# A sandwich of dilated attention and a LoRA projection: the maximum over partitions formed by TensorE and VectorE, the order of the first steps, and the banks of the last three units

## The edit

- The maximum over partitions: TensorE transposes the column of maxima into a row, VectorE reduces the row, and TensorE spreads the result over the partitions with a matmul against a row of ones. GpSimd's all-reduce is gone.
- GpSimd makes wo_c before that maximum, ahead of the steps from LAG_Y on, and VectorE, not GpSimd, normalises the first sequence.
- wqT is centred by ScalarE from a negated first column that VectorE copies. The centring of wvT on VectorE stands wholly behind the second g_lo.
- TensorE does not wait for xT_lo in the step that has no projection; the wait stands ahead of the maximum.
- Idle transposes, of the identity onto itself: 12 before the maximum's transposition, 8 behind its spread, and 8 and 12 in the steps LAG_Y + 2 and LAG_Y + 3.
- u61 and u63 take the score banks for z, u62 the work banks, so that u61 does not wait for u60; u61's output goes to the score banks, u62's to the work banks. The last ffn banks move to the work banks.
- f_ln of the last but one sequence is made by ScalarE; VectorE forms its offset.

```diff
@@ -47,7 +46,7 @@
 LAST_LAG = LAG_TAIL + 6
 
 
-WARM_FIRST, WARM_SECOND = 11, 6
+WARM_FIRST, WARM_SECOND, WARM_MAX, WARM_SPLIT, WARM_FILL = 11, 6, 12, 8, (0, 8, 12)
 
 G_LOAD, G_STATS, G_NORM, G_CLASS, G_XT = 0, 0, 3, 4, 7
 
...
@@ -339,9 +340,9 @@
         half_of = [slice(0, DIL // 2), slice(DIL // 2, DIL)]
         work_banks = [t[:] for t in work]
         score_banks = [score[0][:, (1 + h) * 512:(2 + h) * 512] for h in range(HG)]
-        u_banks = [[score[1][:, h * 512:h * 512 + 256] for h in range(HG)], [work[h][:, 0:256] for h in range(HG)]]
+        u_banks = [[score[1][:, h * 512:h * 512 + 256] for h in range(HG)], [score[0][:, (1 + h) * 512:(1 + h) * 512 + 256] for h in range(HG)]]
         turned_hid = [score[1][:, 1024:1280], score[0][:, 0:256]]
-        ffn_banks = [score[0][:, 512:768], score[0][:, 1024:1280]]
+        ffn_banks = [work[0][:, 0:256], work[1][:, 0:256]]
 
 
         @block.sync
@@ -512,18 +513,9 @@
                     wait_batch(pool, f_ln_ready, p, 1, 1)
                     pool.tensor_tensor(x_out[:], f_ln[:], x_mid[:], ALU.add).then_inc(x_out_ready, 1)
 
-            step(0, 0)
-
-            pool.wait_ge(x_rstd_ready, 1)
-            pool.wait_ge(xn_cleared, 1)
-            for t in range(NP):
-                last = pool.tensor_scalar(xn[:, DIL + t, 1:D], x_in[0][:, t, 1:D], x_mv[:, t, 0:1], x_rstd[:, t:t + 1], ALU.subtract, ALU.mult)
-            last.then_inc(xn_ready, 1)
-            for s in range(1, LAG_Y):
+            for s in range(LAG_Y):
                 step(0, s)
 
-            pool.wait_ge(g_own_max, 1)
-            pool.partition_all_reduce(g_max[:, 1:2], g_max[:, 0:1], P, RMAX).then_inc(g_all_max, 1)
             pool.wait_ge(wo_loaded, 16)
             pool.tensor_tensor(wo_c[:], wo_sb[:], wo_sb[:, :, 0:1].to_broadcast([P, PAIRS_W, D]), ALU.subtract).then_inc(wo_ready, 1)
             for s in range(LAG_Y, LAG_STEPS):
@@ -712,7 +704,7 @@
                     project(py, 1)
                 if ps.valid(TOTAL) and tail:
                     scores_end(ps)
-                if new:
+                if new and py.valid(TOTAL):
 
                     wait_batch(pe, xT_lo_ready, p, 1, 1)
                 if tail:
@@ -754,15 +746,18 @@
                         output(pv, h)
 
 
-            for n in range(WARM_FIRST):
-                pe.transpose(work[1][:, 0:P], ident[:], ident[:])
+            def idle(n):
+
+                for _ in range(n):
+                    pe.transpose(work[1][:, 0:P], ident[:], ident[:])
+
+            idle(WARM_FIRST)
             pe.wait_ge(wq_loaded, 16)
             for c in range(PAIRS_W):
                 last = pe.transpose(score[0][:, c * P:c * P + P], wq_sb[:, c * P:c * P + P], ident[:])
                 if c % 4 == 3:
                     last.then_inc(wq_turned, 1)
-            for n in range(WARM_SECOND):
-                pe.transpose(work[1][:, 0:P], ident[:], ident[:])
+            idle(WARM_SECOND)
             pe.wait_ge(wk_loaded, 16)
             for c in range(PAIRS_W):
                 last = pe.transpose(score[1][:, c * P:c * P + P], wk_sb[:, c * P:c * P + P], ident[:])
@@ -787,6 +782,14 @@
                 if c % 4 == 3:
                     last.then_inc(wv_turned, 1)
 
+            idle(WARM_MAX)
+            pe.wait_ge(xT_lo_ready, 1)
+            pe.wait_ge(g_own_max, 1)
+            pe.transpose(work[0][0:1, 0:P], g_max[:, 0:1], ident[:]).then_inc(g_turned, 1)
+            pe.wait_ge(g_row_max, 1)
+            pe.matmul(work[0][:, P:P + 1], ones_row[:], g_max[0:1, 1:2], start=True, stop=True).then_inc(g_all_max, 1)
+            idle(WARM_SPLIT)
+
             def vo_matmuls(k):
                 first, bank = VO_BANKS[k]
                 for n in range(4):
@@ -815,14 +818,17 @@
             pe.wait_ge(vo_copied, 1)
             vo_matmuls(3)
             pe.wait_ge(y_copied, 2 * HG)
+            idle(WARM_FILL[0])
             pe.matmul(work[1][0:RANK, 0:D], ldT[:], da_sb[:], start=True, stop=True).then_inc(lora_done, 1)
 
             step(0, LAG_Y + 2)
             pe.wait_ge(y_copied, 3 * HG)
+            idle(WARM_FILL[1])
             pe.matmul(work[1][0:UDIM, 0:D], luT[:], lora_a[:], start=True, stop=True).then_inc(lora_done, 1)
 
             step(0, LAG_Y + 3)
             pe.wait_ge(y_copied, 4 * HG)
+            idle(WARM_FILL[2])
             pe.wait_ge(lora_copied, 3)
             pe.matmul(work[1][:, 0:D], lora_c[:], uaT[:], start=True, stop=False)
             pe.matmul(work[1][:, 0:D], w_sb[:], ident[:], start=False, stop=True)
@@ -836,39 +842,39 @@
                 last = pe.transpose(score[0][:, r * P:(r + 1) * P], hid[:, r, :], ident[:])
             last.then_inc(hidT_done, 1)
             wait_step(pe, p_ready, u61, 1, 1)
-            wait_step(pe, added, u60, 1, 1)
-            attend_class(u61, 0, 0)
-            wait_step(pe, u_scaled, u60, 1, 1)
-            attend_local(u61, 0, 0)
+            attend_class(u61, 0, 0, z_score)
+            attend_local(u61, 0, 0, z_score)
             shift_class(u63)
-            attend_local(u61, 1, 0)
-            attend_class(u61, 1, 0)
+            attend_local(u61, 1, 0, z_score)
             shift_local(u63)
+            attend_class(u61, 1, 0, z_score)
             wait_batch(pe, hidT_ready, b6, 1, 1)
             for r in range(DIL):
                 last = pe.matmul(score[0][:, r * P:(r + 1) * P], hidT[:, r, :], weffT[:], start=True, stop=True)
             last.then_inc(ffn_done, 1)
             for h in range(HG):
                 wait_step(pe, z_ready, u61, HG, h + 1)
-                output(u61, h)
+                output(u61, h, score_banks)
 
             wait_step(pe, p_ready, u62, 1, 1)
-            attend_class(u62, 0, 0, z_score)
-            attend_local(u62, 0, 0, z_score)
-            attend_local(u62, 1, 0, z_score)
-            attend_class(u62, 1, 0, z_score)
+            wait_step(pe, added, u60, 1, 1)
+            attend_class(u62, 0, 0)
+            wait_step(pe, u_scaled, u60, 1, 1)
+            attend_local(u62, 0, 0)
+            attend_local(u62, 1, 0)
+            attend_class(u62, 1, 0)
 
             pe.wait_ge(p63_lo_ready, 1)
             wait_step(pe, added, u61, 1, 1)
-            attend_class(u63, 0, 0)
+            attend_class(u63, 0, 0, z_score)
             pe.wait_ge(p63_lo_ready, 2)
             wait_step(pe, u_scaled, u61, 1, 1)
-            attend_local(u63, 0, 0)
-            attend_local(u63, 1, 0)
-            attend_class(u63, 1, 0)
+            attend_local(u63, 0, 0, z_score)
+            attend_local(u63, 1, 0, z_score)
+            attend_class(u63, 1, 0, z_score)
             for h in range(HG):
                 wait_step(pe, z_ready, u62, HG, h + 1)
-                output(u62, h, score_banks)
+                output(u62, h)
             wait_step(pe, z_ready, u63, HG, HG)
             for k in range(2):
                 for h in range(HG):
@@ -897,9 +903,9 @@
                 wait_step(act, z_done, ph, 1, -3)
                 act.activation(p_hi[ph.s % 4][:, cut:SC], p32[ph.s % 2][:, cut:SC], ACT.Copy).then_inc(p_hi_ready, 1)
 
-            def scale_odd(pv):
-
-                u = work[1][:].rearrange("q (r d) -> q r d", r=DIL)
+            def scale_odd(pv, bank=work[1][:]):
+
+                u = bank.rearrange("q (r d) -> q r d", r=DIL)
                 to = att_odd[pv.par] if pv.g == 0 else u_sb[pv.s % 2]
                 wait_step(act, rden_ready, pv, HG, HG)
                 if pv.g > 0:
@@ -993,6 +999,11 @@
             act.dma_start(da_sb[:], down_aux).then_inc(f_loaded, 16)
             act.dma_start(ua_sb[:], up_aux).then_inc(f_loaded, 16)
 
+            for k in range(2):
+                act.wait_ge(wq_col, k + 1)
+                for c in range(4 * k, 4 * k + 4):
+                    last = act.activation(wqT[:, c, :], score[0][:, c * P:c * P + P], ACT.Identity, bias=col0[:, 0, c:c + 1])
+                last.then_inc(wq_ready, 1)
             for s in range(LAG_Y):
                 step(0, s)
 
@@ -1035,15 +1046,19 @@
             wait_batch(act, hidT_done, b6, 1, 1)
             act.activation(hidT[:], score[0][:, 0:512], ACT.Copy).then_inc(hidT_ready, 1)
             scale_odd(u60)
-            copy_z(u61, work_banks)
+            copy_z(u61, score_banks)
             wait_step(act, shifted, u63, 1, 1)
             wait_step(act, p_ready, u63, 1, -1)
             for cols in (slice(0, CLS), slice(CLS, SC)):
                 act.activation(p32[u63.s % 2][:, cols], score[u63.s % 2][:, cols], ACT.Exp, scale=exp_scale).then_inc(exp_ready, 1)
             split_p(u63)
-            scale_odd(u61)
-            copy_z(u62, score_banks)
-            copy_z(u63, work_banks)
+            scale_odd(u61, score_banks[1])
+            copy_z(u62, work_banks)
+            copy_z(u63, score_banks)
+            act.wait_ge(off_ready, 2)
+            for r in range(DIL):
+                last = act.activation(f_ln[:, r, :], ffn[:, r, :], ACT.Identity, bias=t_off[:, r:r + 1], scale=t_rstd[2][:, r:r + 1])
```

(41 more changed lines are left out.)

## The program it belongs to

```python
def _L0_attn_ref(hidden_states, w_q, w_k, w_v, w_o):          # 16 heads of 64
    q = (hidden_states @ w_q).reshape(B, S, H, Dh)            # k and v likewise
    mask = dilated_mask(S)      # same segment of 64, or a distance that is a multiple of 4, up to 256
    scores = jnp.einsum('bqhd,bkhd->bhqk', q, k) * scaling + mask[None, None]
    attn = jax.nn.softmax(scores.astype(jnp.float32), axis=-1)
    out = jnp.einsum('bhqk,bkhd->bqhd', attn, v).reshape(B, S, H * Dh)
    return out @ w_o

def _L0_ffn_ref(hidden_states, W, b, lora_down, lora_up, down_aux, up_aux):
    lilora_weight = up_aux @ (lora_up @ (lora_down @ down_aux))
    return hidden_states @ W.T + b + hidden_states @ lilora_weight.T

x = x + _layernorm(_L0_attn_ref(_layernorm(x), w_q, w_k, w_v, w_o))
x = x + _layernorm(_L0_ffn_ref(_layernorm(x), W, b, lora_down, lora_up, down_aux, up_aux))
```

## Where the time went without the edit

| what | value |
|---|---|
| median of three runs | 627.36 us (627.01 to 629.06) |
| the profiled execution, its own time | 625.32 us |
| its span in the profile | 623.6 us |
| TensorE matmul busy | 584.4 us (94%) |
| VectorE busy | 527.1 us (85%) |
| ScalarE busy | 508.7 us (82%) |
| GpSimd busy | 490.5 us (79%) |
| granted TensorE clock, mean | 0.973 |
| chain that ended last | TensorE 80%, VectorE 11%, GpSimd 4%, issue 3%, ScalarE 2%, DMA 1% |

### One profiled run, no edit

How to read it: one execution, slowest core, us unless ns; L and a number is a source line. 1 busy time by engine, 2 the same in 40 slices (tenths; PEclk the granted TensorE clock), 3 DMA queues, 4 the chain that set the end, 5 groups by cost and what they waited for, 6 DMA issues and landing times.

```text
span 623.6 us, 21799 instructions
## 1 busy us (share of the span) xinstructions
PE 584.4 (94%) x8694; PEld 448.6 (72%) x8694; DVE 527.1 (85%) x1612; ACT 508.7 (82%) x879; POOL 490.5 (79%) x296
## 2 busy tenths in 40 slices
PE   6588999999999999999999999999999999999861
PEld 6355777777777777777777777777777777777761
DVE  4569788798988998998989998999989997989576
ACT  2358898889888898989888898889888898888830
POOL 5436679788889879888899879888898879888732
PEclk9699999999999999999999999999999999999995
DMA  6000000010001000010001000010001000000000
GB/s 194 1 2 19 2 20 1 3 36 2 20 2 36 19 20 2 20 37 3 19 3 37 19 20 2 20 36 3 18 3 38 19 3 2 20 19 3 20 18 17
DMA packets 16393, 12.15 MB, mean 19 GB/s; under 512 B 4287, under 2 KB 13988, under 8 KB 16292
## 3 DMA queue, kind: packets, MB, share of 16 engines
q1 hardware_dynamic: 15824, 10.62, 5.7%
q10 hardware_dynamic: 468, 0.15, 0.1%
HBM read 6.44 MB, written 2.10 MB: 14 GB/s over the span
## 4 chain that ended last, share of the span: by engine, by line
PE 80%; DVE 11%; POOL 4%; issue 3%; ACT 2%; DMA 1%; DVEq 0%; POOLq 0%; ACTq 0%
PE work L643 16%; PE work L617 14%; PE score L566 13%; PE work L634 10%; PE score L573 8%; PE work L559 5%; PE score L583 4%; PE work L561 4%; PE work L560 4%; DVE xv_hi L1163 1%; DVE blk_max L1101 1%; DVE turned L1096 1%; DVE x_stats L1058 1%; DMA y_lo<-shift 1%; PE score L795 1%
## 5 line engine op out<-in xcount | busy, mean ns | idle before, releaser
L450 POOL TENSOR_TENSOR p_lo<-p,p_hi 128x1536 f16<-128x1536 f32 x63 | 195.7, 3106 | 3.2 <-ACT p_hi L917 3.2
L464 POOL TENSOR_TENSOR y_lo<-y_sb,y_hi 128x1024 f16<-128x1024 f32 x64 | 136.6, 2134 | 44.8 <-ACT y_hi L960 44.4
L1096 DVE STREAM_TRANSPOSE turned<-score 128x1536 f32<-128x1536 f32 x64 | 113.2, 1769 | 17.9 <-PE score L573 17.8
L643 PE MATMUL work<-vo,z_sb 128*128 128x128 f32 x992 | 125.0, 279 | 0.0
L643 PEld LDWEIGHTS work<-vo,z_sb 128*128 128x128 f32 x992 | 115.8, 191 | 1.2
L1101 DVE TENSOR_REDUCE blk_max<-turned 128x48 f32<-128x1536 f32 x64 | 112.2, 1753 | 2.2
L980 ACT ACTIVATE p<-score,g_max 128x1024 f32<-128x1024 f32 x126 | 106.3, 900 | 0.3 <-PE score L573 0.3
L953 ACT ACTIVATE y_sb<-work 128x512 f32<-128x512 f32 x128 | 76.3, 596 | 32.9 <-PE work L561 29.1
L444 POOL TENSOR_TENSOR att_odd<-att_odd,u_sb 128x512 f32<-128x512 f32 x54 | 69.2, 1282 | 32.9 <-DVE a_ln L1068 6.5
L974 ACT ACTIVATE z_sb<-work 128x512 f32<-128x512 f32 x122 | 71.4, 597 | 28.6 <-PE work L617 27.1
L960 ACT ACTIVATE y_hi<-y_sb 128x1024 f16<-128x1024 f32 x64 | 67.7, 1057 | 2.0
(11 more groups left out here) (194 smaller groups left out, 1135.5 us busy)
## 6 DMA issues: line engine op xcount, KB each, us to landing
x_in<-_attn_hidden_states_dram SPq DMA_DIRECT2D x8, 256.0 KB, 3.0
xn<-xn SPq DMA_DIRECT2D x32, 64.0 KB, 2.2
x_res<-_attn_hidden_states_dram SPq DMA_DIRECT2D x8, 256.0 KB, 2.8
out_dram<-x_out SPq DMA_DIRECT2D x7, 256.0 KB, 2.4
y_lo<-shift SPq DMA_DIRECT2D x64, 2.0 KB, 1.7
wq_sb<-in_L_attn_w_q_dram SPq DMA_DIRECT2D x1, 512.0 KB, 4.3
wk_sb<-in_L_attn_w_k_dram SPq DMA_DIRECT2D x1, 512.0 KB, 5.9
wv_sb<-in_L_attn_w_v_dram SPq DMA_DIRECT2D x1, 512.0 KB, 7.2
```

The costliest lines, as they stand in the source:

```text
L450: pool.tensor_tensor(p_lo[p.s % 4][:], p32[p.s % 2][:], p_hi[p.s % 4][:], ALU.subtract).then_inc(p_ready, 1)
L464: pool.tensor_tensor(y_lo[p.s % 4][:].rearrange("d h g r i -> d (h g r i)"), y_sb[p.s % 2][:].rearrange("d h n -> d (h n)"), y_hi[p.s % 4] ...
L643: last = pe.matmul(to[h][:, r * P:(r + 1) * P], z_sb[p.s % 2][h][:, r * P:(r + 1) * P], vo[:, h * PAIRS_W + p.g, :], start=True, stop=True)
L1096: dve.transpose(turned[:], score[p.s % 2][:]).then_inc(turned_ready, 1)
```

## A guess before measuring

The prediction took time as set by a ramp to about 48 us, a long TensorE-led steady part and a closing chain, with ramp and close gains carried over in full: 627.4 - 5 - 1.5 = 620.9 us, range 616.5 to 624.8.

## On the chip

The edit saved 2.4% of the run time.

The kernel after takes 612.39 us, median of four runs (611.50 to 613.10), against 627.44 us (627.01 to 629.06): a ratio of 0.9762, 95% interval 0.9732 to 0.9791, 15.05 us less. The traced executions took 625.32 and 613.10 us, so that the traces account for 12.2 of these 15 us; the kernel before took 624.79 to 629.06 us from one execution to the next, and its trace is one of the shorter ones; the other 2.8 us lie between executions of which no trace was kept.

What follows compares the result with a forecast made beforehand.

Steps and rivals of the forecast that it cites:

- the ramp: Start of the kernel, up to about 48 us: 6 us gained, about 1 us given back, net 5 us.
- the close: Closing chain: u61 loses its 1.04 us wait for u_sb, VectorE loses the 1.11 us f_ln; net 1.5 us gained.
- the scale of the folded weights: Ramp, scaling after the maximum over partitions: expected about 1.5 us later than before.
- wo_c made first frees the products, at an estimated 23 us: Ramp, TensorE: with wo_c made before the maximum, value-output products wait only for wvT, at an estimated 23 us.
- twelve idle transposes cost 2.6 us in front of the maximum: Ramp, TensorE: some 2.6 us, priced from six taking 1.49 us, most of it behind a maximum already there.
- The g products start 1.5 us earlier: Ramp, TensorE: g products start about 1.5 us earlier, no longer waiting for xT_lo.
- Two hops cost more than an all-reduce of 0.38 us: Ramp, maximum over partitions: two hops between TensorE and VectorE replace a 0.38 us all-reduce, counted against the gain.
- The idle transposes later in the ramp give back 1 us: Ramp, the later eight and twelve: some 4.5 us of TensorE, mostly in its waits, giving back about 1 us.
- The rest of the ramp: From the products at an estimated 23 us: first scores near 25.5 us, VectorE's first 1536-column transposition near 28.5 us.
- the two estimates behind the scale: Ramp, after the scaling: value-output products at an estimated 23 us, first 1536-column transposition near 28.5 us.

## Looking back

### Why the prediction had the right sign and half the size

The forecast was 6.5 us less, 5 in the ramp and 1.5 in the close; the time fell by 15.05 us. The step that failed is the scale of the folded weights, expected 1.5 us later than before because of idle transposes in front of the maximum: it came 2.2 us earlier.

**The main cause** of the gain is that GpSimd's all-reduce no longer stands ahead of wo_c, nor in the chain that TensorE waits for. The all-reduce over partitions, 0.38 us in its row, keeps GpSimd for some 13 us: about 6 us between the instruction ahead of it and itself (5.60 and 6.04 us in the two traces where it follows closely), and 7 us from its end to the next instruction (7.01, 6.95, 7.07 and 6.92 us in the four traces that have it). In the kernel before, the first part could pass unseen, since GpSimd stood 7.27 us waiting for the maximum anyway; the second held wo_c until 24.94 us and TensorE's value-output products with it. With wo_c put ahead of the all-reduce and nothing else changed, the kernel took 0.9924 of its time (4.7 us less), and then the first part came to light. With the all-reduce put back into the finished kernel, wo_c still ahead of it, it took 618.03 us instead of 612.39 (3.9 us between the two traces). Those two steps are about 10 of the 15.05 us. Both contain some of the clock: with wo_c put ahead, the traced execution, the fastest of eight, had 1.00 from 23.8 us on, where the kernel before has 0.50 up to 30 us; with the all-reduce put back, TensorE stood still for 4.21 us and its granted clock was 0.50 from 20 to 22 us, behind that wait.

The Trainium skill, GPSIMD Engine Reference, section 2.1 Instruction dispatch, says that the first call of a freshly loaded kernel pays a load of approximately 6 us, with no instruction in the profile. By that, the traces agree on the near side of the all-reduce, with 5.60 and 6.04 us. No kernel here calls it twice, so that no run shows whether a later call would pay this again; that the 7 us on the far side are a load as well is not shown by any run either, only their length.

**The second cause, the clock, is shown in part.** Idle transposes alone in the kernel before brought 0.9933 of its time, 4.2 us, with wo_c where it was; but the one trace of that kernel, of its slowest execution, gains only 0.86 us up to the first long transposition, and its clock falls to 0.50 at 30 us. What a fallen clock costs in the ramp is seen in an execution of the kernel after without its added idle transposes: at 0.51 from 18 to 28 us its first long transposition came 3.45 us later. The kernel before differs between executions, in one set of eleven along with its mean granted clock: 625.3 to 625.6 us at 0.976, 628.2 to 628.6 us at 0.970; in another set of ten this does not hold as well, with 625.5 us at 0.973 and 626.2 us at 0.981. Of the 15.05 us between the medians the two traces hold 12.2 us; that the other 2.8 us are the clock is not shown.

Point by point:

- *wo_c made first frees the products, at an estimated 23 us.* The mechanism was right, though what filled the 7.01 us ahead of wo_c was not named: GpSimd was kept by the all-reduce, not by VectorE's statistics, as the bracket of that row has it. With wo_c behind the maximum but no all-reduce, it started 0.08 us after the spread. The products started at 19.12 us, since the scale came earlier than forecast.
- *The scale comes 1.5 us later than before, since twelve idle transposes cost 2.6 us in front of the maximum.* This is the step that failed. The scale came 2.2 us earlier, an error of 3.7 us. The price was taken from six idle transposes at 7.5 us, 0.25 us each. Behind the g products the twelve started 0.109 us apart (13.59 to 14.90 us), and the last started 0.23 us after VectorE's own maximum was ready. With them the maximum's transposition started 0.34 us after that maximum, without them 0.14 us: they cost 0.20 us instead of 2.6. Of the error of 3.7 us, 2.4 are this and 1.4 the g products, in the next point.
- *The g products start 1.5 us earlier.* Right: 1.73 us. What was left out is that in the kernel before most of them ran at a granted clock of 0.50: 3.47 us busy, 2.06 after, and the own maximum came another 1.13 us earlier for it. With the wait for xT_lo put back alone the time was 0.9 us longer.
- *Two hops cost more than an all-reduce of 0.38 us.* Wrong in kind. From own maximum to scaling it is 1.40 us by TensorE and VectorE against 0.71 us, so the row by itself was read correctly; but the instruction's price is the 13 us around it. A 7.01 us hole in the row below stood in the prediction and was not put to its account.
- *The idle transposes later in the ramp give back 1 us.* Wrong: between the first and the third transposition the lead grew from 10.72 to 11.15 us. With the idle transposes the granted clock did stay at 1.00 from 20 to 30 us. Without any of the added ones the median was 612.24 us, no different, but with 610.12 to 616.68 us instead of 611.50 to 613.10.
- *The rest of the ramp.* From the start of the products to the first transposition 5.5 us were forecast and 5.11 measured.
- *The close gives 1.5 us.* It gave 1.17 us in the trace, by another sum, so that the nearness is luck. From the last long transposition to u62's reciprocal the kernel before took 21.69 us and the kernel after 20.52 us, with a wait of 1.63 us for a 2 KB shift row. In the trace without idle transposes, where that wait is missing, it took 18.97 us: 2.7 us, given back in part. The five traces with the new close spread from 18.97 to 21.98 us, the three with the old one from 21.69 to 21.70 us. The close was not run by itself.

Between the two traces, a ramp of 11.1 instead of 5 us is the error; of the 6.1 us, 3.7 are the scale, 1.4 the idle transposes later in the ramp (1 us charged, 0.4 us gained), 0.6 the two estimates behind the scale, and 0.45 come from taking 34.95 - 28.5 us as 6. The near side of the all-reduce, hidden in the kernel before, is no part of this error.

### What to carry to other kernels

Price an engine's special instruction by the gaps around its row, not by the row (shown here for one instruction, called once a launch): look for the idle time ahead of it that ends with "issue" and for the idle time behind it whose named releaser had nothing to do with the next instruction. Put nothing that a first stage needs behind such an instruction. Price work for TensorE from rows of the stretch in which it will run, since the same transposition here cost 0.213 us or 0.109 us.

### What the runs showed of the hardware that I had not expected

- Six idle transposes from 7.63 us on take 0.213 us each to the next group at 8.91 us, twelve from 13.59 us on take 0.109 us each, and the granted clock prints 1.00 for both stretches. The Trainium skill, TensorE: Matmul & The Clock Gate, section Seeing it yourself, warns that the clock's trace events have been seen to be unreliable. By that, the trace agrees: the durations of the first stretch are twice those of the second under the same printed clock; no run tests another reason for the doubling.
- A wait of 1.41 us ahead of the g products was followed by a fall of the granted clock from 1.00 to 0.50 in the kernel before (at 12.8 us), and one of 1.50 us in the kernel after with that wait put back was not. In the close, a wait of 1.76 us for the shift row was followed by a fall in the run with wo_c made late (0.59 from 571.25 to 573.00 us), and one of 1.63 us in the kernel after was not (1.00).
- The 2 KB transfer of the shift row of u62 landed after 1.6 us in four of the eight traces and after 2.8 to 3.3 us in the other four; in the latter 0.02 MB of instructions moved ahead of its last packets, in the former behind them. What orders them, and whether the one delays the other, is not settled.
